# Where the second token group's extra pass stands, and which tokens the last pass serves

### Which function is being tuned?

```python
x = x + _layernorm(_L0_attn_ref(_layernorm(x), ...))     # a small state-space layer, width 96
x = x + _layernorm(_L0_ffn_ref(_layernorm(x), ...))

def _L0_ffn_ref(hidden_states, router_weight, sh_gate, ...):
    ...
    shared = _mlp(x, sh_gate, sh_up, sh_down)            # 2048 -> 8192 -> 2048
    routed = _mlp(x, r_gate, r_up, r_down) * comb_w      # 2048 -> 1024 -> 2048, comb_w from the top 2 logits
    return shared + routed
def _mlp(x, gw, uw, dw):
    g = x @ gw.T
    u = x @ uw.T
    return g * sigmoid(g) * u @ dw.T
```

### What does the change do?

The pass that serves the second group alone (slab 0 again) becomes pass 5 instead of pass 9. Pass 9 now serves both groups, with slab 8. Its down units run token tile by token tile for all eight tiles, and the norm of each tile is worked off while the next tile's down units run. The residual buffers become eight (`x2e`), each loaded once: two in memory that is free before pass 9, four in the gate-and-up ring and two in the first group's `z4T`, as pass 9's gate-and-up units leave them. The statistics of a tile take three VectorE operations instead of five and the bias one instead of two. No Square, norm, shift or output work stands between the gate-and-up units of the last pass any more. Weights, matmuls and bytes are the same in number.

```diff
+BP = 5
-    x2eB = [at(f"s_x2eB{i}", (128, 2048), F32, Q0 + 8 * K * i) for i in range(4)]
-    x2eA = [at(f"s_x2eA{i}", (128, 2048), F32, Q0 + (176 + 8 * i) * K) for i in range(2)]
+    x2e = [at(f"s_x2e{i}", (128, 2048), F32, Q0 + o * K) for i, o in enumerate((176, 184, 0, 8, 16, 24, 64, 72))]
...
+    def slab_of(p):
+        return 0 if p == BP else p - (p > BP)
     def gu_order(p):
         if p == 0:
             return [(k, 0) for k in range(8)]
-        if p == NP - 1:
+        if p == BP:
             return [(k, 1) for k in range(8)]
         return FIRST if p == 1 else BOTH
...
     def dn_order(p):
         if p == 0:
             return [(c2, tt) for c2 in range(2) for tt in range(4)]
+        if p == BP:
+            return [(c2, tt) for c2 in range(2) for tt in range(4, 8)]
         if p == NP - 1:
-            return [(c2, tt) for tt in range(4, 8) for c2 in range(2)]
+            return [(c2, tt) for tt in range(8) for c2 in range(2)]
         return [(c2, tt) for c2 in range(2) for tt in range(8)]
...
 # act_program, between the gate-and-up units of the last pass
-                if p == NP - 1 and k == 1:
-                    e.wait_ge(v_v5, 1)
...
-                if p == NP - 1 and k >= 2 and k < 6:
-                    tt = k - 2
-                    if tt == 0:
-                        e.wait_ge(v_bi, 1)
-                    e.wait_ge(d_x2e[tt % 2], 16 * (tt // 2 + 1))
-                    shift(tt, x2eA[tt % 2][:])
...
 # act_program, behind them
+        sq5(0, 0)
+        sq5(0, 1)
+        for tt in range(1, NTT):
+            sq5(tt, 0)
+            r5(tt - 1)
+            if tt == NTT - 1:
+                shift(tt - 1, 0, 2048)
+            sq5(tt, 1)
+            if tt < NTT - 1:
+                shift(tt - 1, 0, 2048)
         r5(7)
-        shift_b(7, 0, 1024)
-        shift_b(7, 1024, 2048)
+        shift(7, 0, 1024)
+        shift(7, 1024, 2048)
...
 # dve_program
+        def stat5(tt):
+            e.wait_ge(v_ev, u_dn(NP - 1, 1, tt) + 1)
+            e.tensor_scalar(col(C_NS5, tt), col(C_S5A, tt), col(C_S5B, tt), -INV_D,
+                            ALU.add, ALU.mult).then_inc(v_s5, 1)
+            e.wait_ge(v_s5, 2 * tt + 1)
+            e.tensor_scalar(col(C_BI, tt), col(C_NS5, tt), col(C_NS5, tt), 2048.0,
+                            ALU.mult, ALU.mult).then_inc(v_s5, 1)
+            e.wait_ge(v_s5, 2 * tt + 2)
+            e.wait_ge(a_q5, 2 * tt + 2)
+            e.scalar_tensor_tensor(col(C_E2, tt), col(C_Q5A, tt), col(C_Q5B, tt), col(C_BI, tt),
+                                   ALU.add, ALU.subtract).then_inc(v_v5, 1)
...
-                if p == NP - 1:
-                    if k == 0:
-                        e.wait_ge(v_ev, u_dn(NP - 2, 1, 3) + 1)
-                        stat5(0, 4, 0)
-                    elif k == 1:
-                        bias5(0, 4, 0)
-                    elif k >= 3 and k < 7:
-                        fin(k - 3, x2eA[(k - 3) % 2])
...
+        d_out(z, 0, 0)
+        d_out(z, 1, 0)
+        for tt in range(1, NTT):
+            d_out(z, 0, tt)
+            if tt < NTT - 1:
+                if tt >= 2:
+                    fin(tt - 2, 0, 2048, tt - 1)
+                stat5(tt - 1)
+                d_out(z, 1, tt)
+                bias5(tt - 1)
+            else:
+                stat5(tt - 1)
+                bias5(tt - 1)
+                fin(tt - 2, 0, 2048, tt - 1)
+                d_out(z, 1, tt)
+        fin(6, 0, 1024, 7)
+        stat5(7)
+        bias5(7)
+        fin(6, 1024, 2048, 7)
+        fin(7, 0, 1024, 8)
+        fin(7, 1024, 2048, 9)
...
 # sp_program
+        e.wait_ge(p_un, base(NP - 1))
+        for tt in range(NTT):
+            if tt >= 2:
+                e.wait_ge(p_un, u_gu(NP - 1, min(tt + 2, 7), 1) + 1)
+            e.dma_start(out=x2e[tt][:], in_=x2_st[tt]).then_inc(d_x2e[tt], 16)
```

More of the change, by code:

```diff
@@ L293, in build_program @@
                          "v_xp", "v_fix", "v_vc", "v_xc")]
-    p_r1, a_r1, a_r1e, v_b5 = [sem(n) for n in ("p_r1", "a_r1", "a_r1e", "v_b5")]
+    p_r1, a_r1, a_r1e = [sem(n) for n in ("p_r1", "a_r1", "a_r1e")]
     v_cv, g_dut, a_e, a_l, a_sig, v_u, a_ubf, p_xpj, a_dbc, p_dt, a_ab, a_sp, a_rl = [
@@ L312, in build_program @@
         sem(n) for n in ("a_q5", "v_s5", "v_v5", "a_r5", "v_bi", "a_x2b", "v_o")]
-    d_x2e, d_x2f, d_out, d_ouu = sems("d_x2e", 2), sems("d_x2f", 4), sems("d_out", 2), sems("d_ouu", 4)
+    d_x2e, d_out = sems("d_x2e", 8), sems("d_out", 8)
     FIRST = [(0, 0), (1, 0), (2, 0), (0, 1), (1, 1), (3, 0), (2, 1), (3, 1)] + [
@@ L327, in base @@
     def base(p):
-        return 0 if p == 0 else 16 + 32 * (p - 1)
+        return 32 * p - 16 * (p > 0) - 16 * (p > BP)
     def u_gu(p, k, g):
@@ L333, in g_no @@
     def g_no(p, k, g):
[L334 to L338, removed]
-        if p == NP - 1:
-            return base(p) + 8 + 2 * (tt - 4) + c2
-        return base(p) + 16 + 8 * c2 + tt
+        return base(p) // 2 + gu_order(p).index((k, g))
     def dn_order(p):
@@ L345, in dn_order, with u_dn @@
             return [(c2, tt) for c2 in range(2) for tt in range(4)]
+        if p == BP:
+            return [(c2, tt) for c2 in range(2) for tt in range(4, 8)]
         if p == NP - 1:
-            return [(c2, tt) for tt in range(4, 8) for c2 in range(2)]
+            return [(c2, tt) for tt in range(8) for c2 in range(2)]
         return [(c2, tt) for c2 in range(2) for tt in range(8)]
+    def u_dn(p, c2, tt):
+        return base(p) + len(gu_order(p)) + dn_order(p).index((c2, tt))
     def last_gu(p, k):
@@ L354, in last_dn, with pass_before @@
         return u_dn(p, c2, 3 if p == 0 else 7)
+    def pass_before(p, g):
+        return p - 2 if p == BP + 1 and g == 0 else p - 1
     def q_of(n):
@@ L1041, in act_program @@
         turned(7)
-        def shift(tt, b):
-            e.activation(b, b, AF.Identity, bias=col(C_BI, tt)).then_inc(a_x2b, 1)
         for p in range(1, NP):
@@ L1059, in act_program @@
                     e.activation(colA(C_EX, 0, 8), colA(C_DD, 0, 8), AF.Exp).then_inc(a_ex, 1)
-                if p == NP - 1 and k == 1:
-                    e.wait_ge(v_v5, 1)
-                    e.activation(colA(C_LN, 0, 4), colA(C_E2, 0, 4), AF.Ln, scale=-1.0, bias=EPS).then_inc(a_r5, 1)
-                    e.wait_ge(a_r5, 1)
-                    e.activation(colA(C_R5, 0, 4), colA(C_LN, 0, 4), AF.Exp, scale=-0.5).then_inc(a_r5, 1)
-                if p == NP - 1 and k >= 2 and k < 6:
-                    tt = k - 2
-                    if tt == 0:
-                        e.wait_ge(v_bi, 1)
-                    e.wait_ge(d_x2e[tt % 2], 16 * (tt // 2 + 1))
-                    shift(tt, x2eA[tt % 2][:])
@@ L1071, in act_program @@
[L1071 to L1080, removed]
@@ L1081, in sq5 @@
         def sq5(tt, c2):
             e.wait_ge(v_ev, u_dn(NP - 1, c2, tt) + 1)
-            e.wait_ge(a_q5, 2 * tt + c2)
-            o = 2048 * (tt - 4) + 1024 * c2
-            e.activation(junk[:, 0:1024], facc[1][:, o:o + 1024],
+            if tt or c2:
+                e.wait_ge(a_q5, 2 * tt + c2)
+            else:
+                e.wait_ge(a_q4, NTT)
+            o = 2048 * (tt % 4) + 1024 * c2
+            e.activation(junk[:, 0:1024], facc[tt // 4][:, o:o + 1024],
                          AF.Square, accum_out=col(C_Q5A + c2, tt)).then_inc(a_q5, 1)
@@ L1088, in r5 @@
         def r5(tt):
-            e.wait_ge(v_v5, tt - 2)
-            e.activation(col(C_LN, tt), col(C_E2, tt), AF.Ln, scale=-1.0, bias=EPS).then_inc(a_r5, 1)
-            e.wait_ge(a_r5, 2 * tt - 5)
+            e.wait_ge(v_v5, tt + 1)
+            e.activation(col(C_LN, tt), col(C_E2, tt), AF.Ln, scale=INV_D, bias=EPS).then_inc(a_r5, 1)
+            e.wait_ge(a_r5, 2 * tt + 1)
             e.activation(col(C_R5, tt), col(C_LN, tt), AF.Exp, scale=-0.5).then_inc(a_r5, 1)
[L1094 to L1112, removed]
+        def shift(tt, lo, hi):
+            e.wait_ge(v_bi, tt + 1)
+            e.wait_ge(d_x2e[tt], 16)
+            e.activation(x2e[tt][:, lo:hi], x2e[tt][:, lo:hi], AF.Identity, bias=col(C_BI, tt)).then_inc(a_x2b, 1)
@@ L1291, in d_out @@
                 return
-            last = u_dn(p - 1, c2, tt)
+            last = u_dn(pass_before(p, g), c2, tt)
             e.wait_ge(v_ev, last + 1)
-            if (p == NP - 2 and g == 0) or p == NP - 1:
+            if p == NP - 1:
                 e.scalar_tensor_tensor(f, s[:, :], 1.0, f, ALU.mult, ALU.add,
@@ L1467, in combine @@
             e.wait_ge(v_cmb, 5)
[L1469 to L1485, removed]
-            e.wait_ge(v_nsh, NTT)
[L1487 to L1492, removed]
+        def stat5(tt):
[9 more added lines that the diff above has]
+                                   ALU.add, ALU.subtract).then_inc(v_v5, 1)
@@ new lines, in bias5, with fin @@
+        def bias5(tt):
+            e.wait_ge(v_v5, tt + 1)
+            e.wait_ge(a_r5, 2 * tt + 2)
+            e.wait_ge(v_nsh, NTT)
```

(49 more changed lines are left out.)

### Where does the old version spend its time?

One profiled execution on the slowest core, in us unless ns is written; L12 is line 12 of the kernel. 1 busy time (PEld: TensorE's weight loads), 2 busy tenths in 40 slices (PEclk: granted clock), 3 DMA queues, 4 the chain that ended last, 5 costly groups with the idle time before them and its releaser, 6 DMA issues.

```text
span 1752.7 us, 19683 instructions; the slowest of 8 cores (1743.1 to 1752.7 us)
## 1 busy us (share of the span) xinstructions
PE 1647.0 (94%) x7648; PEld 748.6 (43%) x7648; DVE 506.0 (29%) x686; ACT 287.5 (16%) x454; POOL 98.3 (6%) x156
## 2 busy tenths in 40 slices
PE   5586999899999999999999999999999999999976
PEld 3133434344444444444444444444444444444432
DVE  3776787201310230022013211310130122102225
ACT  0457634400010000000000000000000000000314
POOL 2030130000000000000000000000000000000000
PEclk9687999999999999999999999999999999999988
DMA  9936686643344345325433444353325425543675
GB/s 150 194 94 151 138 145 123 146 92 73 57 89 80 65 73 96 73 49 104 86 75 64 81 75 81 61 96 72 73 54 105 82 49 106 110 78 57 105 193 216
DMA packets 24186, 171.32 MB, mean 98 GB/s; under 512 B 4448, under 2 KB 4576, under 8 KB 7328
## 3 DMA queue, kind: packets, MB, share of 16 engines
q0 software_dynamic: 17632, 135.01, 43.2%
q1 hardware_dynamic: 6464, 35.05, 5.7%
HBM read 288.28 MB, written 16.78 MB: 174 GB/s over the span
## 4 chain that ended last, share of the span: by engine, by line
PE 87%; DVE 3%; DMA 3%; issue 3%; ACT 2%; POOL 0%; DVEq 0%; ACTq 0%; SPq 0%; POOLq 0%
PE big L549 54%; PE big L570 27%; PE big L495 1%; DMA out<-s_x2eA 1%; DMA s_xtB<-xtok 1%; PE big L407 1%; DVE s_xs L1193 1%; PE big L399 1%; DMA s_o<-ones 1%; PE big L418 1%; PE big L473 1%; PE big L484 0%; DVE s_dBu L1184 0%; ACT s_z4T L854 0%; DMA s_x2eA<-x_stash 0%
## 5 line engine op out<-in xcount | busy, mean ns | idle before, releaser
L549 PE MATMUL big<-s_z4T,s_gubuf 128*128 128x512 bf16 x4608 | 1008.1, 381 | 5.7 <-ACT s_z4T L854 5.7
L549 PEld LDWEIGHTS big<-s_z4T,s_gubuf 128*128 128x128 bf16 x4608 | 451.3, 98 | 555.8 <-issue 20.5
L570 PE MATMUL big<-s_wdbuf,s_h 128*128 128x512 bf16 x2304 | 503.6, 381 | 9.0 <-DVE s_h L1275 9.0
L570 PEld LDWEIGHTS big<-s_wdbuf,s_h 128*128 128x128 bf16 x2304 | 226.2, 98 | 285.2 <-issue 16.0
L1275 DVE TENSOR_TENSOR s_h<-big,s_gs 128x512 bf16<-128x512 f32 x136 | 94.1, 692 | 824.6 <-PE big L549 801.2
L1056 ACT ACTIVATE s_gs<-big 128x512 bf16<-128x512 f32 x133 | 79.3, 597 | 1193.8 <-PE big L549 1193.7
L1300 DVE TENSOR_TENSOR s_facc<-big,s_facc 128x1024 f32<-128x1024 f32 x96 | 117.5, 1224 | 217.6 <-PE big L570 217.6
L1559 POOL DMA_DIRECT2D s_gubuf<-Wgu x80 | 42.5, 533 | 957.2 <-PE big L549 946.9
L1193 DVE TENSOR_TENSOR_SCAN s_xs<-s_dA,s_state,s_dBu 128x512 f32<-128x512 f32 x36 | 47.6, 1322 | 8.1 <-DVE s_dBu L1184 7.2
L813 ACT ACTIVATE s_dA<-big,s_A 128x512 f32<-128x512 f32 x48 | 32.9, 685 | 45.2 <-PE big L473 29.9
L1562 POOL DMA_DIRECT2D s_wdbuf<-Wdn x20 | 10.8, 538 | 490.5 <-PE big L570 467.5
(11 more groups left out here) (190 smaller groups left out, 526.5 us busy)
## 6 DMA issues: line engine op xcount, KB each, us to landing
s_gubuf<-Wgu POOLq DMA_DIRECT2D x80, 1024.0 KB, 8.5
s_wdbuf<-Wdn POOLq DMA_DIRECT2D x20, 2048.0 KB, 15.3
s_xcb<-xTc POOLq DMA_DIRECT2D x16, 512.0 KB, 20.8
x_stash<-s_mrA SPq DMA_DIRECT2D x6, 1024.0 KB, 14.5
s_xtA<-xtok SPq DMA_DIRECT2D x4, 1024.0 KB, 11.6
s_xtB<-xtok SPq DMA_DIRECT2D x4, 1024.0 KB, 7.8
s_x2eA<-x_stash SPq DMA_DIRECT2D x4, 1024.0 KB, 6.6
out<-s_x2eA SPq DMA_DIRECT2D x4, 1024.0 KB, 7.1
```

The costliest lines, as they stand in the source:

```text
L549: m = e.matmul(slot[q_of(n)][:, 512 * up:512 * up + 512], gubuf[L % NGR][:, 2048 * up + 128 * kk:2048 * up + 128 * kk + 128], z4T[g][:, 51 ...
L570: m = e.matmul(slot[q_of(n)][:, 512 * b:512 * b + 512], h_sb[g][:, 512 * k + 128 * (tt % 4):512 * k + 128 * (tt % 4) + 128], wdbuf[G % 2][ ...
```

### What were the times without the change?

| | before |
|---|---|
| median of 3 runs | 1752.3 us (1749.84 to 1753.16) |
| profiled execution, its own time | 1754.24 us |
| its span, slowest core (core 1) | 1752.7 us (all cores: 1743.1 to 1752.7) |
| PE busy | 1647.0 us (94%) |
| gate-and-up matmuls, L549 | 1008.1 us, idle before 5.7 us |
| down matmuls, L570 | 503.6 us, idle before 9.0 us |
| DVE busy | 506.0 us (29%) |
| ACT busy | 287.5 us (16%) |
| mean granted TensorE clock of core 1 | 0.967 |

### What happened to the run time?

The edit hardly moved the run time (-0.41%).

The changed kernel takes 1745.06 us (median of 21 runs) beside 1753.16 us for the kernel before (21 runs); the ratio is 0.9959, with a 95% interval of 0.9948 to 0.9970. That is 7.2 us less (0.0041 x 1753.16), between 5.3 and 9.1 us. The forecast was 11.4 us. The ratio is taken over the executions with no die slowed down, the medians over all of them, so the two differ a little.

What follows compares the result with a forecast made beforehand. TensorE was taken to bound the kernel from first pass to last: 1752.3 - 9.0 (waiting) - 1.6 (lost clock) - 0.8 (tail) = 1740.9 us, with a range of 1737.0 to 1745.5.

Steps and rivals of the forecast that it cites:

- a gap of TensorE: Pass 9, before its down matmuls: 9.02 us idle behind ScalarE's shifts waiting for residual loads; removal gives back 9.0 us.
- the clock behind it: Start of pass 9's down phase: 0.60 granted, 128 matmuls in 29.39 us instead of 27.8; gives back 1.6 us.
- the tail behind the last matmul: After the last matmul: 16.2 us stays nearly whole; fewer statistics operations and an earlier half tile save an estimated 0.8 us.
- The two terms: Pass 9's waiting before the down matmuls, 9.0 us, and lost clock behind it, 1.6 us, both given back.
- The norms under the down phase: Last pass, eight tiles: estimated 6 us of VectorE work per tile against 6.9 us of matmuls; TensorE should not wait.
- The way in which it could have become slower: Pass 5: four slabs each 3 us late plus clock falls cost some 17 us, about 1758 us; slower overall 0.03.

### Why was the prediction right in its cause and too large in its size?

A gain of 11.4 us was forecast: 9.0 from a gap of TensorE, 1.6 from the clock behind it, 0.8 from the tail behind the last matmul. The kernel gained 7.2 us. The main cause of the gain is that the gap and the low clock behind it went, which is worth 9.4 us in the mean of the cores. The step that failed is the tail: it became 2.0 us longer where 0.8 us less was forecast, since a chain over two engines takes 7.68 us for a tile of which TensorE delivers one every 6.9 us.

**The gap of TensorE in the last pass.** The prediction said that the down matmuls of the last pass began 9.0 us late since ScalarE, which works in program order, stood waiting for residual loads with Silu operations behind it, and that taking the shifts out from between the units gives this back. That is right. In the changed kernel no core has a gap there, and the time from pass 1 (its last 13 units of 16) to the last matmul is 1395.1 us instead of 1404.4, 9.4 us less in the mean of the cores. With only the residual loads of the kernel before made early, and pass order and norm work left as they were, the gap went as well, and the kernel took 1743.31 us, a ratio of 0.9945 (0.9929 to 0.9962). These are rows of core 1 of the kernel before (start, duration in us, engine, line), with the queue of SyncE (SPq), which issues outputs and residual loads in program order:

```profile
1677.91 2.34 DVE L1491 SCALAR_TENSOR_TENSOR s_x2eA<-s_facc,s_cols,s_x2eA 128x2048 f32<-128x2048 f32 x1
1688.15 0.32 SPq L1689 DMA_DIRECT2D s_x2eA<-x_stash  x1
1688.56 0.38 SPq L1686 DMA_DIRECT2D out<-s_x2eA  x1
...
1697.38 0.32 SPq L1689 DMA_DIRECT2D s_x2eA<-x_stash  x1
...
1705.35 1.06 ACT L1056 ACTIVATE s_gs<-big 128x512 bf16<-128x512 f32 x2
```

The load for tile 3, the last of the first group (1697.38), could start only when the output of tile 1 had left the same buffer. That output took 8.75 us, by the chain of waits of core 1, and the load behind it 5.98 us. The output itself started late: tile 1 was finished at 1680.25, but SyncE stood until 1688.15 waiting for the output of tile 0, so as to issue the load for tile 2. Weight loads were not in the way of this last step: from 1688 to 1704 us their DMA queue moved less than 0.01 MB on this core. The Trainium skill, Perfetto Trace Analysis, section Tensor Engine Instruction, says that ACT and DVE are "strict FIFO"; the trace agrees, the Silu at 1705.35 following the shift that had waited for its load until 1703.44.

**The clock behind the gap.** The prediction added 1.6 us for matmuls at the lower clock. For core 1, on which it was read, that is right. TensorE had stood idle for 9.02 us, and behind that the first weight loads of the down phase came 0.43 us apart until 1710.3 us, twice the usual 0.216 (256 of them in 55.13 us in the changed kernel's last down phase): the lower of the two levels, 1.2 GHz, and over the 4 us from 1707 to 1711 a mean granted clock of 0.60.

```profile
1707.31 0.15 PEld L570 LDWEIGHTS big<-s_wdbuf,s_h 128*128 128x128 bf16 x1 [0.28 <-issue]
1707.74 0.15 PEld L570 LDWEIGHTS big<-s_wdbuf,s_h 128*128 128x128 bf16 x1 [0.27 <-issue]
```

In the changed kernel the granted clock is 1.00 throughout the down phase, and the down matmuls' busy time fell by 1.7 us. The Trainium skill, TensorE: Matmul & The Clock Gate, Part 1, says that "the default state is throttled, and activity releases the throttle"; the trace agrees, the clock being low behind the idle stretch and 1.00 again from 1711 us.

**The size for the slowest core.** The two terms, 10.6 us, were read on core 1, the slowest of one execution and the one with the longest gap (9.0 us; the others had 5.7 to 8.7). On core 1 the time from pass 1 to the last matmul fell by 10.7 us (1406.4 to 1395.7), as forecast. In the mean of the cores it fell by 9.4 us: 7.4 us of gap, and 2.0 us by which the down phase ran longer than the 27.79 us that it takes without a gap. Against the mean, the two terms were about 1 us too large. Whether they were too large for the slowest core stays open. In this one trace the cores that came late out of the front also had the longer gaps (5.7 and 6.4 us on the two earliest, 7.9 to 9.0 us on the three latest), so the slowest core may well have lost more than the mean.

**The norms under the down phase, and the tail.** Here the prediction failed. It reasoned that VectorE's work for a tile, an estimated 6 us, fits in TensorE's 6.9 us, and so gave the tail 0.8 us less, for fewer statistics operations and an earlier half tile; that the engines could be late at the end of the down phase it put at nothing. The work did fit: VectorE was busy for 5.4 us in a turn. TensorE did not wait either, as predicted. But VectorE's final sum, statistics and eviction, ScalarE's Square of what was evicted and its shift, and again VectorE's final sum form a chain over two engines, each of which works in program order, and one turn takes 7.68 us. The two engines fell behind turn by turn. The eviction of the second half of the last tile but one began some 4 us after its matmuls (1723.22, where they had ended two units of 3.46 us before the last matmul at 1726.02), and that of the last half 5.6 us after the last matmul, at 1731.64. The tail became 18.6 us instead of 16.6, 2.0 us more where 0.8 less was forecast. With only the final sum moved one place later a turn takes 6.91 us, the tail falls to 15.1 us, and the kernel takes 1740.26 us, a ratio of 0.9928 (0.9913 to 0.9944). With only the last eviction moved to the front of the last tile's work the tail fell by 1.4 us. So the main cause of the longer tail is the chain.

The kernel before had this chain already, in its trace, and the prediction did not follow it. There the final sums of the second group came 8.1 us apart on all eight cores, the later one of these two released by ScalarE's shift (core 1):

```profile
1727.29 2.35 DVE L1491 SCALAR_TENSOR_TENSOR s_x2eB<-s_facc,s_cols,s_x2eB 128x2048 f32<-128x2048 f32 x1
...
1735.39 2.35 DVE L1491 SCALAR_TENSOR_TENSOR s_x2eB<-s_facc,s_cols,s_x2eB 128x2048 f32<-128x2048 f32 x1 [0.18 <-ACT s_x2eB L1044]
```

Only four tiles went through it there, and eight do in the changed kernel, so that the lateness has more turns to add up; no run varied the number of tiles alone.

What comes behind the last eviction did get shorter, as forecast, and by more. From the Square of the last eviction to the end core 1 needs 10.9 us (1733.02 to 1743.9) where it needed 12.5 (1740.21 to 1752.7): 0.5 us less up to the last shift and 1.1 us less from there. No run tells the shorter statistics and the earlier half tile apart. The 3.1 us that the Square came later (7.0 us after the last matmul instead of 3.9) ate it up.

**The way in which it could have become slower.** The prediction held it possible that pass 5 would be starved of weights, with 1 MB of them used up every 6.9 us and loads of 16.4 us. It was not: with a DMA share of 0.95 its 256 gate-and-up matmuls took 55.42 us, no longer than 256 take in other passes. With the single-group pass as pass 8 they took the same, and the ratio was 0.9951 (0.9935 to 0.9968), so the place of the pass is worth nothing that these runs show.

### What carries over to other kernels?

Before work is moved out from between the units of the engine that sets the time, look at what it waits for: here two more residual buffers, filled a pass earlier, took the gap away in the old order (ratio 0.9945). When a norm runs one tile behind the matmuls, adding up each engine's work is not enough. Follow one turn through the engines in program order, from an operation to its next instance, and compare that length with the time of a tile; moving one operation behind the next eviction took 7.68 us to 6.91.

### What did the runs show of the hardware that was not expected?

A pass that serves half the tokens takes its weights twice as fast, and the loads kept the DMA engines at a share of 0.95 with eight cores doing the same. Each 1 MB load of gate-and-up weights took 14.9 us to land (median of core 1, 979 to 1062 us; 7.9 us over the whole run), twice the 6.9 us in which TensorE uses one up, and TensorE did not stop once: the loads were issued ahead, one every 6.9 us, so that more than one was under way at a time.

A longer gap did not cost more clock behind it. In the kernel before, the eight cores' gaps of 5.7 to 9.0 us were followed by down phases that took 1.1 to 2.9 us more than 27.79 us, and the largest loss, 2.9 us, stood behind the shortest gap.
